# Spreading table entries, expert ordering, weight loads and first tiles over the steps of an attention and expert kernel

## What was changed

Table entries are written one at every odd step or less (two a step after attention) with the last group of four batches cut in two; the ordering of the experts is cut in seven parts, one a step; the table is read and turned 8 steps earlier; the first two tiles are gathered and transposed before the last pairs; the weight units are loaded one or two a step, the first into a buffer of its own, and the splits are moved accordingly.

```diff
-LAST_STEP = NB * NP + 25
+LAST_STEP = NB * NP + 26
...
-GROUPS = ((0, 8), (8, 16), (16, 22), (22, 25), (25, 28), (28, 32))
+GROUPS = ((0, 8), (8, 16), (16, 22), (22, 25), (25, 28), (28, 30), (30, 32))
...
-        room = (1 if t < 208 else 2) if t % NP in (3, 7) else 2 if t >= 224 and t % NP in (1, 5) else 0
-        if t >= PAIRS - NP:
-            room = 4 if t < PAIRS else 8
+        room = 1 if t % NP in (3, 7) or t % 2 == 1 and t >= 152 else 0
+        if t >= PAIRS:
+            room = 2
+        elif t >= NP * 28 + 16:
+            room = 0
...
-SPLITS = {-3: (0,), -2: (1,), -1: (2, 3), 1: (4,), 2: (5,), 3: (6,), 4: (7,), 6: (8,), 7: (9,), 8: (10,), 9: (11,), 11: (12,), 12: (13,), 13: (14,), 15: (15,),
-          16: (16,), 17: (17,), 19: (18,), 24: (19,), 25: (20,)}
+SPLITS = {-7: (0,), -2: (1,), -1: (2,), 0: (3,), 1: (4,), 2: (5,), 3: (6,), 4: (7,), 7: (8,), 9: (9,), 10: (10,), 11: (11,), 13: (12,), 14: (13,), 15: (14,), 17: (15,),
+          18: (16,), 19: (17,), 21: (18,), 24: (19,), 25: (20,)}
 SPLITS = {PAIRS + n: units for n, units in SPLITS.items()}
-TILE_SPLITS = {6: (21, 22, 23), 7: (24, 25), 8: (26, 27), 9: (28, 29), 10: (30, 31)}
-LOADS = {t + 1: [u + 4 for u in units if u + 4 not in (8, 9, 10, 11)] for t, units in SPLITS.items() if t < LAST_STEP}
-LOADS[PAIRS - 4] = [0, 1, 2, 3]
-LOADS[PAIRS + 5] = [8, 9, 10, 11]
-TILE_LOADS = {6: (24, 25, 26, 27), 7: (28, 29), 9: (30, 31)}
+TILE_SPLITS = {6: (21,), 7: (22, 23), 8: (24, 25), 9: (26, 27), 10: (28, 29), 11: (30, 31)}
+LOADS = {-16: (0,), -4: (1, 2), -3: (3,), -2: (4,), 0: (5,), 1: (6,), 2: (7,), 4: (8,), 5: (9, 10), 6: (11,), 9: (12,), 11: (13,), 12: (14,), 13: (15,),
+         14: (16,), 15: (17,), 16: (18,), 18: (19,), 19: (20,), 20: (21,), 22: (22,), 26: (23,)}
+LOADS = {PAIRS + n: units for n, units in LOADS.items()}
+TILE_LOADS = {6: (24, 28, 29), 7: (25,), 8: (26, 27), 11: (30, 31)}
 ORDER_STEP = CHAIN + 10
-TURN_STEP = CHAIN + 12
-READ_STEP = PAIRS - 15
-SLOTS_STEP = PAIRS - 4
+READ_STEP = CHAIN + 17
+SLOTS_STEP = CHAIN + 20
+GATHER_STEPS = (PAIRS - 9, PAIRS - 7)
+FILL_STEPS = (PAIRS - 5, PAIRS - 3)
...
+            if u == 0:
+                return g_space[:, :]
...
-                    sp.wait_ge(order_known, 1)
-                    sp.wait_ge(pv_done, PAIRS - NP)
...
-                if 4 <= u < 28 and u // 4 != 2:
-                    sp.wait_ge(unit_low, u - 3)
...
+                if u == 0:
+                    sp.wait_ge(order_known, 1)
+                    sp.wait_ge(kvlo_done, 2 * NB)
+                if u == 1:
+                    sp.wait_ge(pv_done, PAIRS - NP)
+                if u == 8:
+                    sp.wait_ge(pv_done, PAIRS)
+                if u in (24, 28):
+                    sp.wait_ge(out_done, NB)
+                if 4 <= u < 28:
+                    sp.wait_ge(unit_low, u - 3)
...
+                for n in range(2):
+                    if t == FILL_STEPS[n]:
+                        turn(n)
...
-            turn(0)
...
-                if i + 2 < TILES:
+                if i >= 0 and i + 2 < TILES:
...
-                if t == SLOTS_STEP + 1:
-                    for s in range(2):
-                        pool.wait_ge(stored[s], (FIRST_BATCHES + 1 - s) // 2 * 32)
-                    pool.wait_ge(slots_known, 1)
-                    gather(0)
-                    gather(1)
+                for n in range(2):
+                    if t == GATHER_STEPS[n]:
+                        for s in range(2):
+                            pool.wait_ge(stored[s], (FIRST_BATCHES + 1 - s) // 2 * 32)
+                        pool.wait_ge(slots_known, 1)
+                        gather(n)
...
-            def order_experts():
...
-            def tile_rows(part):
+            def order_experts(turn):
+
+                if turn == 0:
+                    dve.wait_ge(placed, FIRST_GROUPS)
+                    dve.wait_ge(set_small, 5)
+                    dve.wait_ge(peak_done, PARTS)
+                    grid = work[A, 0:E * E].rearrange("p (e f) -> p e f", e=E)
+                    s_then(dve.scalar_tensor_tensor(out=key[A, :], in0=base[A, :], scalar=float(E), in1=iota_e[A, :], op0=ALU.mult, op1=ALU.subtract))
+                    s_then(dve.tensor_tensor(grid, key[A, None, :].broadcast_to((LQ, E, E)), key[A, :, None].broadcast_to((LQ, E, E)), ALU.is_gt))
+                    s_then(dve.tensor_reduce(place_of[A, :], grid, AX.X, ALU.add))
+                if turn == 1:
+                    s_then(dve.tensor_tensor(in_slot[A], place_of[A, None, :].broadcast_to((LQ, E, E)), iota_e[A, :, None].broadcast_to((LQ, E, E)), ALU.is_equal))
+                    by_slot(slot_expert, iota_e)
+                if turn == 2:
+                    dve.tensor_copy(order_i[A, :], slot_expert[A, 0:E]).then_inc(order_known, 1)
+                    dve.tensor_scalar(values[A, 2], slot_expert[A, :], E - 1.0, None, ALU.min)
+                    s_then(dve.tensor_scalar(slot_row[A, :], slot_expert[A, :], float(EXPERT_HALVES), None, ALU.mult))
+
...
+            def tile_begins():
...
+            def tile_rows(part):
...
-                if t == ORDER_STEP:
-                    order_experts()
-                if t == ORDER_STEP + 1:
+                if 0 <= t - ORDER_STEP < 3:
+                    order_experts(t - ORDER_STEP)
+                if t == ORDER_STEP + 3:
                     tiles_of_experts(0.0)
+                if t == ORDER_STEP + 4:
                     by_slot(slot_tiles, tiles_f)
+                if t == ORDER_STEP + 5:
+                    tile_begins()
+                if t == ORDER_STEP + 6:
                     tile_rows(0)
-                if t == TURN_STEP:
+                if t == SLOTS_STEP:
+                    copy_slots(0, 352 + 2 * FIRST_TILES)
                     copy_tiles(0, 352)
+                if t == SLOTS_STEP + 2:
                     used = slice(0, E)
                     s_then(dve.tensor_scalar(slot_end[A, used], slot_begin[A, used], -1.0, float(FIRST_TILES), ALU.mult, ALU.add))
                     s_then(dve.scalar_tensor_tensor(out=slot_used[A, used], in0=slot_end[A, used], scalar=0.0, in1=slot_tiles[A, used], op0=ALU.max, op1=ALU.min))
-                if t == SLOTS_STEP:
-                    copy_slots(0, 352)
...
-                if t == TURN_STEP:
+                if t == SLOTS_STEP:
                     pe.wait_ge(top_done, 2 * (t // NP - 2))
                     turn_tiles(0, 352)
-                if t == SLOTS_STEP:
-                    pe.wait_ge(top_done, 2 * (t // NP - 2))
-                    turn_slots(0, 352)
+                    turn_slots(0, 352 + 2 * FIRST_TILES)
```

More of the change, by code:

```diff
@@ L482, in load_part @@
                 sp.dma_start(w_part[:, 1].rearrange("p (c d) -> p c d", c=2), part_rows(1, part)).then_inc(part_loaded, 16)
-            slot_register = {}
-            def load_unit(u):
-                if u == 0:
-                    sp.wait_ge(order_known, 1)
-                    sp.wait_ge(pv_done, PAIRS - NP)
[L491 to L494, removed]
-                if 4 <= u < 28 and u // 4 != 2:
-                    sp.wait_ge(unit_low, u - 3)
[L497 to L502, removed]
             load(0)
@@ L512, in _, with load_unit, turn @@
             sp.dma_start(table.rearrange("(r a) n -> r (a n)", a=2), table_fill[0:TABLE_ROWS // 2].rearrange("p a d -> p (a d)")).then_inc(filled, 16)
+            slot_register = {}
+            def load_unit(u):
+                if u == 0:
[9 more added lines that the diff above has]
+                    sp.wait_ge(unit_low, u - 3)
+                if u >= 30:
+                    sp.wait_ge(unit_low, u - 1)
+                if u % 4 == 0:
+                    slot_register[u // 4] = sp.value_load(order_i[0:1, u // 4:u // 4 + 1], min_val=0, max_val=E - 1)
+                staged = unit_staged(u) if u % 4 < 2 else unit_staged(u).rearrange("p (c d) -> p c d", d=D)
+                sp.dma_start(staged, unit_source(u, slot_register[u // 4])).then_inc(unit_loaded[unit_slot(u)], 16)
+            def turn(n):
+                sp.wait_ge(x_read[n % 2], (n // 2 + 1) * 32)
+                if n >= 2:
+                    sp.wait_ge(h_done, 4 * (n - 2) + 4)
+                for a in range(2):
+                    sp.dma_start_transpose(xt_sb[:, n % 2, :, a * 128:a * 128 + 128], xs_parts[:, n % 2, a]).then_inc(x_turned[n % 2], 16)
             def step(t):
@@ L562, in step @@
                     sp.dma_start(b2_sb, b2.partition_broadcast(128)).then_inc(b2_loaded, 16)
[L564 to L570, removed]
             for t in STEPS:
@@ L1514, in step @@
                     pe.wait_ge(o_moved[s], 16 * (ob // 2 + 1))
-                    if t == TURN_STEP + 1:
-                        pe.wait_ge(tiles_known, 1)
                     if t == SLOTS_STEP + 1:
                         pe.wait_ge(slots_known, 1)
+                        pe.wait_ge(tiles_known, 1)
                     if ob >= 1:
```

## What the kernel has to compute

```python
# x: 32 x 112 x 256, ctx_1024: 32 x 375 x 256; 16 heads of 64; 8 experts, top 2, hidden size 1024
x = x + tanh(g_xattn[0]) * xattn(ctx_1024, layernorm(x))     # keys and values: 375 of ctx and 112 of x
xf = layernorm(x).reshape(T, D)
gate_scores = softmax(xf @ gate_w)
topk_scores, topk_idx = top_k(gate_scores, 2)
topk_scores = topk_scores / sum(topk_scores)
h = gelu(einsum('td,edf->etf', xf, w1) + b1[:, None, :])
y = einsum('etf,efd->etd', h, w2) + b2[:, None, :]
x = x + tanh(g_ffn[0]) * (the two chosen experts' y, weighted by topk_scores)
```

## The kernel as it stood

| what | before |
| --- | --- |
| median of 3 runs | 1769.18 us (1767.91 to 1771.01) |
| profiled execution, its span | 1766.65 us, 1764.9 us |
| TensorE (PE) busy | 1650.7 us, 94% |
| VectorE (DVE) busy | 1256.8 us, 71% |
| ScalarE (ACT) busy | 1229.0 us, 70% |
| GpSimd (POOL) busy | 1283.2 us, 73% |
| weight units, 28 of them by one line | 512 KB each, 5.2 us from issue to landing |
| chain that ended last | PE 81%, DVE 9%, ACT 4%, issue 2%, SyncE's queue 2% |

### One profiled run, no edit

The page is one execution under the profiler, slowest core; times in us unless marked ns, Lnnn a source line. Parts: engine busy times, 40 slices in busy tenths (PEclk is TensorE's granted clock), DMA queues, the critical chain, the costliest instruction groups (busy, mean ns, idle before and its releaser), DMA issues.

```text
span 1764.9 us, 42362 instructions
## 1 busy us (share of the span) xinstructions
PE 1650.7 (94%) x14914; PEld 1151.9 (65%) x14914; DVE 1256.8 (71%) x3004; ACT 1229.0 (70%) x2803; POOL 1283.2 (73%) x1448
## 2 busy tenths in 40 slices
PE   3999999999999999999999999998885988999997
PEld 1556666666666666666666666665554877888886
DVE  6777777777877777777777787788755775655553
ACT  3687888878778887877788878876665555544442
POOL 4477878787878888888888888898575464555443
PEclk9999999999999999999999999999987998999999
DMA  4268776777677768777776767755569756544443
GB/s 147 62 128 145 148 147 136 149 147 146 138 136 151 140 140 151 145 141 138 138 143 138 147 128 145 141 106 100 104 109 224 201 117 150 96 76 70 70 68 31
DMA packets 634297, 226.80 MB, mean 129 GB/s; under 512 B 573930, under 2 KB 624914, under 8 KB 633708
## 3 DMA queue, kind: packets, MB, share of 16 engines
q1 hardware_dynamic: 617964, 207.41, 57.8%
q0 software_dynamic: 15552, 16.67, 6.1%
q10 hardware_dynamic: 576, 0.01, 0.0%
HBM read 67.72 MB, written 16.83 MB: 48 GB/s over the span
## 4 chain that ended last, share of the span: by engine, by line
PE 81%; DVE 9%; ACT 4%; issue 2%; SPq 2%; DMA 1%; POOL 1%; ACTq 0%; POOLq 0%; DVEq 0%
PE proj_ps L1426 38%; PE scores_ps L1602 10%; PE scores_ps L1469 10%; PE proj_ps L1615 9%; PE pv_ps L1504 5%; PE tail_ps L1526 4%; PE pv_ps L1506 2%; DVE v_sb L1230 2%; ACT v_sb L875 2%; DVE passed L1081 2%; PE scores_ps L1426 1%; PE proj_ps L1576 1%; ACT p_space L795 1%; DVE k_lo L1224 1%; ACT g_space L910 1%
## 5 line engine op out<-in xcount | busy, mean ns | idle before, releaser
L629 POOL TENSOR_TENSOR p_parts<-p_space,p_parts 112x487 f16<-112x487 f32 x512 | 561.6, 1120 | 114.2 <-ACT p_parts L804 113.4
L795 ACT ACTIVATE p_space<-scores_ps,shift 112x487 f32<-112x487 f32 x508 | 335.6, 665 | 15.7 <-DVE passed L1081 9.2
L1081 DVE TENSOR_SCALAR_CACHE_REDUCE passed<-scores_ps 112x487 f16<-112x487 f32 x502 | 302.5, 660 | 25.0 <-PE scores_ps L1469 24.9
L861 ACT ACTIVATE k_hi<-proj_ps 128x488 fp32r<-128x488 f32 x250 | 144.6, 578 | 224.1 <-PE proj_ps L1426 223.9
L804 ACT ACTIVATE p_parts<-p_space 112x487 f16<-112x487 f32 x512 | 276.6, 608 | 0.0
L1230 DVE SCALAR_TENSOR_TENSOR v_sb<-proj_ps,v_sb 128x512 f16<-128x512 f32 x251 | 173.4, 691 | 144.1 <-ACT v_sb L875 144.1
L910 ACT ACTIVATE g_space<-scores_ps,b_sb,undo 128x256 f32<-128x256 f32 x280 | 139.4, 561 | 177.3 <-PE scores_ps L1602 176.0
L1504 PE MATMUL pv_ps<-v_sb,pt_space 128*128 128x128 f16 x2048 | 217.8, 221 | 15.7 <-DMA pt_space<-p_parts 15.3
L1224 DVE TENSOR_TENSOR k_lo<-proj_ps,k_hi 128x488 fp32r<-128x488 f32 x250 | 165.9, 664 | 82.9 <-ACT k_hi L861 81.0
L1602 PE MATMUL scores_ps<-xt_space,arena 128*128 128x256 f16 x1680 | 194.5, 277 | 19.4 <-issue 11.6
L1426 PE MATMUL proj_ps<-kv_hi,wkv_hi 128*128 128x488 f16 x500 | 187.2, 374 | 12.8 <-DVE v_sb L1230 9.9
(11 more groups left out here) (285 smaller groups left out, 3541.1 us busy)
## 6 DMA issues: line engine op xcount, KB each, us to landing
w_part<-in_L_ffn_w_dram SPq DMA_DIRECT2D x64, 256.0 KB, 3.6
arena<-in_L_ffn_w_dram SPq DMA_DIRECT2D x28, 512.0 KB, 5.2
ctx_sb<-in_ctx_dram SPq DMA_DIRECT2D x32, 375.0 KB
pt_space<-p_parts SPq DMA_TRANSPOSE x256, 4.0
x_sb<-in_x_dram SPq DMA_DIRECT2D x32, 112.0 KB
res_sb<-in_x_dram SPq DMA_DIRECT2D x32, 112.0 KB, 5.4
out_dram<-x_sb SPq DMA_DIRECT2D x32, 112.0 KB
xn_dram<-xn SPq DMA_DIRECT2D x32, 112.0 KB
```

What stands on the lines that cost most here:

```text
L629: pool.tensor_tensor(p_parts[0:LQ, p % PS, h, 1, 0:LK], p_f[0:LQ, p % 2, h, 0:LK], p_parts[0:LQ, p % PS, h, 0, 0:LK], ALU.subtract).then_i ...
L795: act.activation(p_f[0:LQ, p % 2, h, 0:LK], score_bank(p, h)[0:LQ, 0:LK], ACT.Exp, bias=shift[0:LQ, p // 2 % 2, n:n + 1], scale=-1.0, accu ...
L1081: dve.tensor_scalar(passed_of(p, h), score_bank(p, h)[0:LQ, 0:LK], P_SHIFT, None, ALU.add, ALU.min, accum_out=shift[0:LQ, p // 2 % 2, n:n ...
```

## Forecast, written ahead of the run

TensorE, busy for 94% of the span, was taken to bound the kernel, so only its holes could be won back. The terms 18 + 4 + 5 - 1 = 26 us gave 1743 us, range 1729 to 1757.

## On the chip

Run time stayed within half a per cent, down by 0.33%.

The changed kernel takes 1764.61 us (median of 20 runs, 1759.13 to 1768.49) against 1770.28 us for the kernel before (20 runs); the ratio is 0.9967, interval 0.9956 to 0.9978. It is faster by 0.3%, not by the 1.5% that were forecast. The profiled execution's span went from 1764.9 to 1761.8 us, 3.1 us. TensorE is busy for 1652.8 us, against 1650.7. Of the table, only the turning of its slots moved by 8 steps: the read stands 15 steps ahead of the end of attention in both kernels (`CHAIN + 17` is `PAIRS - 15`).

The account below looks back on a forecast made before the run.

Parts of the forecast that it names:

- The passage from attention to the tiles: From 1300 us to the first expert matmul: 30 to 32 us in place of 50, a gain of about 18 us.
- Two waits: TensorE's waits of 11.79 us for the probabilities' transposition and 7.30 us for the first tile's transposed tokens; both go.
- Ordering the experts in portions: During attention: seven portions hold VectorE less, so most of TensorE's 4.7 us wait for q_lo goes, some 4 us.
- The hole among the tiles: Wait of 10.1 us behind eight table entries ahead of a GpSimd gather; four remain in front, gaining 5 us.
- Later weights for the tiles and more transpositions in a busy queue, 1 us: In the expert tiles: a cost of 1 us set against the gains.
- The prediction's rival: Loads waiting for splits in SyncE's in-order queue delay transpositions 2 to 3 us each, about 1776 us; chance of slower 0.06.

## Afterwards

### Why the prediction was wrong

The main cause is the place of the last weight units. The change splits units 22 to 31 one tile later than the kernel before, the last two of an expert's four units directly ahead of the tile that needs them, in VectorE's list behind the result of the tile that TensorE has just finished. That opened holes of 3.02, 3.43 and 4.68 us ahead of tiles 9, 11 and 13, and the 48 matmuls after the last two took 7.08 us in place of 5.40, at a granted clock of 0.91 over the stretch from 1480 to 1520, against 1.00 in the kernel before. With the two lines that schedule these loads and splits put back, the kernel took 1750.18 us in place of 1764.61; with these two lines alone put into the kernel before, it showed the same holes and took 1787.21 us in place of 1769.09. For the hole ahead of tile 9 the splits are only the last of two reasons: 2.80 us of it stayed with the lines put back, and what holds the tile there is open.

The terms of the forecast, each against the profiles:

- The passage from attention to the tiles was to bring 18 us. From the first scores of the last eight pairs to the first expert matmul it went from 50.8 to 41.6 us, 9.2 us. Two waits were to go, and one did: the first tile's tokens were there, and that wait of 7.30 us vanished. That spreading the loads takes out the other failed: the transposed probabilities still came late, and TensorE waited 10.6 us for them in place of 11.79. With the first unit split four steps later, the way was 39.2 us, so 2.4 us were VectorE's. For the rest the trace gives a reason that wasn't tried: GpSimd had finished two pairs of heads at 1323.43, and their transpositions left SyncE at 1327.69, behind loads, the output's transposition (3.96 us), which stood there before as well, and that of the second tile (2.56 us), which is new there.
- Ordering the experts in portions was to bring 4 us. TensorE's wait of 4.7 us for the queries' low part (q_lo) behind it is gone; short waits of 2.1 us in all (1232 to 1258 us) stand in its place. The lead at the last eight pairs is 6.9 us, and part of it is chance: in the kernel before TensorE waited 5.26 us for the keys' low part (k_lo) behind a VectorE operation of 128x1 that took 4.38 us and has nothing to do with the ordering (it took 0.72 us in the changed kernel, where another 128x1 operation took 4.53 and a wait of 2.33 us for q_lo follows it). With the late splits alone put into the kernel before, which leaves its attention as it was, the same operation took 1.70 us and the wait 1.70.
- The hole among the tiles was to shrink by 5 us. Ahead of tile 8 it went from 10.09 to 4.12 us, but the lead grew only from 13.9 to 17.1 us between tiles 7 and 8, 3.2 us, as TensorE's matmuls just ahead of it have short new waits (2.1 us in all), which the profile puts to no engine.
- "Later weights for the tiles and more transpositions in a busy queue, 1 us" is the step that failed most. It measured 13.9 us between tile 8 and tile 14; putting the schedule back gave 11.9 us of them back, and putting it into the kernel before cost 14.8 us there. The two schedule tables stood in the diff, and which tile needs which unit could be counted from them: unit 23, needed by tile 9, moved from the end of tile 6 to the end of tile 7.
- Between tile 0 and tile 7 another 2.2 us of lead were lost; where isn't shown.

Together: 6.9 + 9.2 - 2.2 + 3.2 - 13.9 = 3.2 us, and the profiled spans are 3.1 us apart (the medians 5.7). That the kernel with the late splits back in their old tiles comes near the forecast of 1743 us (1750.18) is in part luck, as the passage brought half of its 18 us and chance some of what stands ahead of it. The prediction's rival, that SyncE's order holds things back in a dozen places, did not occur at that size; it shows at tile 13, whose units' loads stand behind that tile's transposition, and perhaps ahead of the last pairs.

### What to carry to other kernels

When a change moves preparation about, work out for each consumer how much time is left between the end of its preparation and its start, also at the end of the list, where the moves look small: a piece that was a tile ahead and is now just in time can cost its whole length in each round (2.47 us of splits, holes of 3.02 to 4.68 us). Work for the next tile that stands in an engine's list behind a wait for the end of the current one is never ahead of time; with the splits put ahead of the result, 7 us of 14 came back. And a lead that is won early is only worth what the narrowest place after it lets through, so follow it by the starts of the same pieces in both traces, not by sums of waits.

### What the runs showed of the hardware

VectorE's split of the first unit took 5.44 us where the same operation takes 1.28 elsewhere. Timelines of the changed kernel, VectorE and GpSimd:

```profile
1301.95 5.44 DVE L1135 SCALAR_TENSOR_TENSOR arena<-g_space,scale_i,arena 128x1024 f16<-128x1024 f32 x1 [1.57 <-ACT arena L830]
...
1323.91 1.28 DVE L1135 SCALAR_TENSOR_TENSOR arena<-arena,scale_i 128x1024 f16<-128x1024 f32 x1 [2.71 <-ACT arena L830]
```

```profile
1301.44 2.18 POOL L638 TENSOR_TENSOR p_parts<-p_space,p_parts 112x487 f16<-112x487 f32 x2
1303.57 0.61 POOL L682 TENSOR_TENSOR o_space<-o_space,inv_sum 112x256 f32<-112x256 f32 x1
1304.14 2.17 POOL L638 TENSOR_TENSOR p_parts<-p_space,p_parts 112x487 f16<-112x487 f32 x2
```

GpSimd had begun 0.5 us earlier and went on without a pause until 1306.31; the split ended at 1307.39, 1.08 us after that. It looks as if VectorE stood still until the last of these five operations was done. Two VectorE operations of 128x1 did the same beside five such operations, one in the kernel before, to 1223.12 (GpSimd to 1223.10), and one in the changed kernel, to 1210.96 (GpSimd to 1210.95). First VectorE and GpSimd of the kernel before, then of the changed one:

```profile
1218.74 4.38 DVE L1056 TENSOR_TENSOR undo<-scale_i 128x1 f32<-128x1 f32 x1
...
1218.24 2.18 POOL L629 TENSOR_TENSOR p_parts<-p_space,p_parts 112x487 f16<-112x487 f32 x2
...
1220.94 2.16 POOL L629 TENSOR_TENSOR p_parts<-p_space,p_parts 112x487 f16<-112x487 f32 x2
```

```profile
1206.43 4.53 DVE L1060 SCALAR_TENSOR_TENSOR peak_e<-peak_e 128x1 f32<-128x1 f32 x1
...
1331.68 1.69 DVE L1135 SCALAR_TENSOR_TENSOR arena<-arena,scale_i 128x1024 f16<-128x1024 f32 x1 [3.06 <-ACT arena L830]
...
1332.25 1.64 POOL L644 TENSOR_TENSOR o_parts_space<-o_space,o_parts_space 112x256 f16<-112x256 f32 x1
```

It isn't always so. The split at 1331.68 began beside a GpSimd operation that ended at 1332.29 and was done at 1333.37, and here GpSimd's next operation stood still: 1.64 us in place of 0.67. With the first unit's split four steps later, it took 1.78 us. What decides whether VectorE gets in after one operation or only after five isn't shown.

The Trainium skill, "SBUF — State Buffer", section "SBUF: two separate sides", says that VectorE, in an operation with two SBUF inputs, and GpSimd, in one that reads SBUF, share a pair of ports, which the one that starts first holds for a whole instruction while the other stands still. The traces agree that one stands still for the other (VectorE 5.44 against 1.28 us, GpSimd 1.64 against 0.67), but in three places VectorE stood through five of GpSimd's instructions, not one.
